# First rows of attention 1 made in the last shared batch, last third rows in a tile and banks of their own, dense products moved

## What was changed

Eight things change. The barrier `experts_done` of all engines goes. Statistics and shift of batch 0 for attention 1 are made by VectorE in the last shared batch, behind chunks 4 and 7, and ScalarE makes the rows of batch 0 right behind its last shared chunk; the matrix engine waits for `s_hid` and, before the first output, for `s_added`. The first rows of attention 1 are written to a tile of their own, `xn_late`. The third rows of the last batch go to `xn_late` too, are turned in banks 0 and 1, and so wait neither for `amax_done`, `x3_turned` nor `x3T_kept` of the batch before. Dense products: 14 and 5 are new around the first rows of the experts; 8 in place of 4 ahead of the last two third rows; 6 ahead of the wait for the last `x3T_kept` in place of 4 behind it; 9 in place of 16 ahead of the second all-row maximum; 6 in place of 4 in the last step of attention 0 that has them.

```diff
--- before.py
+++ after.py
@@ -258,6 +258,7 @@
     zeros = here("zeros", [P, C], F32)
     diag = here("diag", [P, KC, P], F32)
     y_back = nc.alloc_sbuf_tensor_at("y_back", [P, TILES, C], F32, offset=ring_at)
+    xn_late = nc.alloc_sbuf_tensor_at("xn_late", [P, TB, C], F32, offset=ring_at + 40 * 1024)
     xn3 = nc.alloc_sbuf_tensor_at("xn3", [P, TB, C], F32, offset=half_ring + 4 * 1024)
 
 
@@ -430,7 +431,6 @@
         end_phase(sp, "sorted_done", 4)
         for i in range(EARLY + 1, B):
             load_rows(i)
-        end_phase(sp, "experts_done")
 
 
         def store_out(i):
@@ -604,7 +604,6 @@
         gather(0)
         for i in range(EARLY):
             combine(i)
-        end_phase(pool, "experts_done")
 
         def attend1(s, _):
             if has(s + 3):
@@ -739,6 +738,8 @@
             ln = f"ln{2 * n}"
 
             def out_bank(b, half, odd):
+                if n == 1 and isinstance(b, int) and b == 0:
+                    pe.wait_ge(sem("s_added"), B)
                 apart(pe, ("at_pT", after(n, b + 1)),
                       (f"at_added{half}", after(n, b)))
                 if n == 0:
@@ -767,18 +768,22 @@
                 if n == 1:
                     keep_busy(0, 4)
                 at_least(pe, f"{ln}_done", f + 1)
+                rows = (xn, xn_late)[n]
                 for k in range(KC):
                     for j in range(TB):
-                        ins = pe.transpose(ps[:, k, j * P:(j + 1) * P], xn[:, j, k * P:(k + 1) * P], ident[:, :])
+                        ins = pe.transpose(ps[:, k, j * P:(j + 1) * P], rows[:, j, k * P:(k + 1) * P], ident[:, :])
                 ins.then_inc(sem("at_turned"), 1)
 
             def turn_third(g):
-                at_least(pe, "x3T_kept", g)
-                keep_busy(6, 4)
+                last = isinstance(g, int) and g == B - 1
+                rows, bank = (xn_late, 0) if last else (xn3, 6)
+                if not last:
+                    at_least(pe, "x3T_kept", g)
+                keep_busy(bank, 8 if isinstance(g, int) and g >= B - 2 else 4)
                 at_least(pe, "xn3_ready", g + 1)
                 for k in range(KC):
                     for j in range(TB):
-                        ins = pe.transpose(ps[:, 6 + k, j * P:(j + 1) * P], xn3[:, j, k * P:(k + 1) * P], ident[:, :])
+                        ins = pe.transpose(ps[:, bank + k, j * P:(j + 1) * P], rows[:, j, k * P:(k + 1) * P], ident[:, :])
                 ins.then_inc(sem("x3_turned"), 1)
 
             def step(s, odd):
@@ -793,7 +798,7 @@
                 if second:
                     pe.wait_ge(sem("turned_dve"), 3)
                 if n == 0 and s < B:
-                    keep_busy_early(0, 4)
+                    keep_busy_early(0, 4 if s < B - 1 else 6)
                 stages = [(turn_probs, b), (turn_rows, f)]
                 for turn, i in (stages if n == 0 else stages[::-1]):
                     if has(i):
@@ -974,7 +979,9 @@
             if not first:
                 down(g - 1, weights_at(g - 1))
 
+        keep_busy(7, 14)
         turn_rows(0)
+        keep_busy(7, 5)
         repeat(pe, SORTED - 1, expert_block)
         expert_block(SORTED - 1, more=False)
         turn_hidden(SORTED - 1, 0)
@@ -984,7 +991,7 @@
         pe.wait_ge(sem("piece_split"), 3 * (E + 2))
         for i in range(EARLY, B):
             shared_batch(i, 1)
-        end_phase(pe, "experts_done")
+        pe.wait_ge(sem("s_hid"), B * MC)
 
         attend(1)
 
@@ -995,8 +1002,8 @@
             pe.wait_ge(sem("max_found"), n + 1)
             pe.matmul(ps[:, 6, P:P + 1], ones_f[0:1, :], top_one[0:1, n:n + 1], start=True, stop=True).then_inc(sem("all_max_ready"), 1)
 
+        keep_busy(3, 6)
         pe.wait_ge(sem("x3T_kept"), B)
-        keep_busy(0, 4)
         all_rows_max(0)
         keep_busy(0, 10)
 
@@ -1020,7 +1027,7 @@
         pairs(pe, B, gate_and_up)
 
         pe.wait_ge(sem("h_made"), (M2 - 1) * B)
-        keep_busy(7, 16)
+        keep_busy(7, 9)
         all_rows_max(1)
         keep_busy(7, 12)
 
@@ -1082,7 +1089,7 @@
             at_least(act, "at_turned", after(n, i))
             at_least(act, f"ln{2 * n}_shift", i + 1)
             for j in range(TB):
-                ins = act.activation(xn[:, j, :], x_sb[:, ds(i * TB + j, 1), :].rearrange("p t c -> p (t c)"), ACT.Identity,
+                ins = act.activation((xn, xn_late)[n][:, j, :], x_sb[:, ds(i * TB + j, 1), :].rearrange("p t c -> p (t c)"), ACT.Identity,
                                      bias=shift[:, j:j + 1], scale=rstd[0][:, j:j + 1])
             ins.then_inc(sem(f"ln{2 * n}_done"), 1)
 
@@ -1132,7 +1139,8 @@
 
             def copy_third(g):
                 at_least(act, "x3_turned", g + 1)
-                act.copy(x3T[:, :, ds(g * SEQ, SEQ)], ps[:, 6:8, :]).then_inc(sem("x3T_kept"), 1)
+                bank = 0 if isinstance(g, int) and g == B - 1 else 6
+                act.copy(x3T[:, :, ds(g * SEQ, SEQ)], ps[:, bank:bank + 2, :]).then_inc(sem("x3T_kept"), 1)
 
             def step(s, odd):
                 f, b, h, g = s + 1, s, s - 1, s - 2
@@ -1176,10 +1184,12 @@
                         if has(f + 1):
                             first_rows(0, f + 1)
                     else:
+                        last = isinstance(h, int) and h == B - 1
                         at_least(act, "row_scales", h + 1)
-                        at_least(act, "amax_done", h)
-                        at_least(act, "x3_turned", h)
-                        normalised(h, xn3).then_inc(sem("xn3_ready"), 1)
+                        if not last:
+                            at_least(act, "amax_done", h)
+                            at_least(act, "x3_turned", h)
+                        normalised(h, xn_late if last else xn3).then_inc(sem("xn3_ready"), 1)
                 if n == 1 and has(g):
                     copy_third(g)
                 if n == 0 and isinstance(s, int) and s == B:
@@ -1191,8 +1201,6 @@
                     at_least(act, "logits_ps", h + 1)
                     act.copy(logits[:, ds(h * TB, TB), :], ps[:, 3, 0:TB * E].rearrange("p (j e) -> p j e", j=TB))\
                        .then_inc(sem("logits_kept"), 1)
-            if n == 1:
-                first_rows(1, 0)
             skewed(act, step, n)
             if n == 1:
                 copy_third(B - 1)
@@ -1254,7 +1262,7 @@
         end_phase(act, "sorted_done", 4)
         for i in range(EARLY, B):
             shared_batch(i, more=(i + 1 < B))
-        end_phase(act, "experts_done")
+        first_rows(1, 0)
 
         attend(1)
 
@@ -1469,7 +1477,8 @@
                     row_stats(b, ln_after, 1)
                 if n == 1 and has(h):
                     at_least(dve, "xn3_ready", h + 1)
-                    dve.tensor_reduce(amax[:, ds(h, 1)], xn3[:, :, :].rearrange("p j c -> p (j c)"), X, ALU.max,
+                    rows = xn_late if isinstance(h, int) and h == B - 1 else xn3
+                    dve.tensor_reduce(amax[:, ds(h, 1)], rows[:, :, :].rearrange("p j c -> p (j c)"), X, ALU.max,
                                       apply_absolute_value=True).then_inc(sem("amax_done"), 1)
 
             def step_and_weights(s, odd):
@@ -1490,8 +1499,6 @@
                     ins.then_inc(sem("down_diag"), 1)
 
             if n == 1:
-                first_stats(n, 0)
-                first_rows(n, 0)
                 first_stats(n, 1)
             skewed(dve, step_and_weights, n)
 
@@ -1573,6 +1580,10 @@
                     shared_rows_low(i + 1)
                 at_least(dve, "s_hi", n + 1)
                 dve.tensor_tensor(out=s_lo[m % 4][:, :], in0=here, in1=s_hi[m % 4][:, :].bitcast(F32), op=ALU.subtract).then_inc(sem("s_lo"), 1)
+                if isinstance(i, int) and i == B - 1 and m == 4:
+                    first_stats(1, 0)
+                if isinstance(i, int) and i == B - 1 and m == 7:
+                    first_rows(1, 0)
                 if isinstance(i, int) and i == 0 and m < 5:
                     (choose, count_up, place_experts, place_tokens, name_blocks)[m]()
 
@@ -1615,7 +1626,6 @@
         end_phase(dve, "sorted_done", 4)
         for i in range(EARLY, B):
             shared_batch(i, more=(i + 1 < B))
-        end_phase(dve, "experts_done")
 
         link(dve.tensor_scalar(clip_sig[:, :], clip_sig[:, :], 1.0 / QMAX, None, ALU.mult))
         attend(1)
```

## What the kernel has to compute

```python
def _act_fake_quant(x, clip_factor):
    scale = jax.nn.sigmoid(clip_factor) * jnp.max(jnp.abs(x)) / QMAX
    return jnp.clip(_ste_round(x / scale), -QMAX - 1.0, QMAX) * scale
...
x = x + _L0_xattn_ref(_layernorm(x, axis=-1), ctx_1024, ...)
x = x + _L0_ffn_ref(_layernorm(x, axis=-1), L0_ffn_w1s, L0_ffn_w2s, L0_ffn_w3s, L0_ffn_W1, ...)
x = x + _L1_xattn_ref(_layernorm(x, axis=-1), ctx_1024, ...)
x = x + _L1_ffn_ref(_layernorm(x, axis=-1), L1_ffn_clip_x, L1_ffn_clip_down, ...)
return x
```

## Baseline

| what | value |
| --- | --- |
| times of three runs | 1062.40, 1066.57, 1071.51 us |
| profiled execution: its time / its span | 1065.58 / 1064.0 us |
| mean granted TensorE clock | 0.966 of full speed |
| PE busy (matmul) | 981.3 us, 92% of the span |
| DVE, ACT, POOL busy | 529.7, 404.1, 454.2 us |
| chain that ended last | PE 79%, DVE 9%, ACT 5%, issue 4%, DMA 1% |

### One profiled run, no edit

The page is one execution under the profiler, slowest core; times in us unless marked ns, Lnnn a source line. Parts: engine busy times, 40 slices in busy tenths (PEclk is TensorE's granted clock), DMA queues, the critical chain, the costliest instruction groups (busy, mean ns, idle before and its releaser), DMA issues.

```text
span 1064.0 us, 18108 instructions
## 1 busy us (share of the span) xinstructions
PE 981.3 (92%) x5562; PEld 782.0 (73%) x5563; DVE 529.7 (50%) x1038; ACT 404.1 (38%) x675; POOL 454.2 (43%) x277
## 2 busy tenths in 40 slices
PE   6999999999999979999999999999899799877764
PEld 3668777887888868888888888888788667532243
DVE  2587864537533423323332333333246369749887
ACT  4433314332323222323323323323233357557495
POOL 3554430578200045631888483790077042125212
PEclk9999998999999989999999999999999879979989
DMA  9661011223200013220234231420032011100028
GB/s 305 191 213 41 40 60 40 86 93 138 99 20 0 20 44 110 69 108 25 86 126 148 106 101 69 148 69 25 21 94 65 0 40 60 60 0 1 0 32 127
DMA packets 49364, 81.95 MB, mean 77 GB/s; under 512 B 5552, under 2 KB 37296, under 8 KB 49328
## 3 DMA queue, kind: packets, MB, share of 16 engines
q0 software_dynamic: 14928, 43.52, 13.4%
q1 hardware_dynamic: 32192, 37.69, 10.9%
q10 hardware_dynamic: 2208, 0.28, 0.2%
HBM read 53.95 MB, written 26.48 MB: 76 GB/s over the span
## 4 chain that ended last, share of the span: by engine, by line
PE 79%; DVE 9%; ACT 5%; issue 4%; DMA 1%; DVEq 0%; PEldq 0%; PEld 0%; POOL 0%; ACTq 0%; SPq 0%; POOLq 0%
PE ps L927 21%; PE ps L888 16%; PE ps L954 11%; PE ps L664 10%; PE ps L899 6%; PE ps L935 3%; PE ps L813 3%; PE ps L655 2%; PE ps L660 1%; PE ps L772 1%; DVE stats L1327 1%; DVE s_lo L1575 1%; PE ps L942 1%; ACT h_all L1294 1%; PE ps L834 1%
## 5 line engine op out<-in xcount | busy, mean ns | idle before, releaser
L487 POOL TENSOR_TENSOR ring<-stage,ones_f 128x2048 fp32r<-128x2048 f32 x27 | 97.8, 3623 | 229.2 <-DVEq L129 112.8
L927 PE MATMUL ps<-ring,x_hi 128*128 x624 | 179.5, 409 | 2.5 <-DVE x_lo L1598 2.5
L888 PE MATMUL ps<-sx_hi,ring 128*128 128x512 f32 x512 | 169.3, 396 | 2.7 <-SPq L129 2.2
L1588 DVE TENSOR_TENSOR hid<-ps,gelu 128x512 f32<-128x512 f32 x78 | 53.9, 692 | 165.1 <-ACT gelu L1220 165.1
L927 PEld LDWEIGHTS ps<-ring,x_hi 128*128 128x128 f32 x624 | 113.2, 190 | 24.4 <-issue 3.0
L489 POOL TENSOR_TENSOR ring<-stage,ring 128x2048 fp32r<-128x2048 f32 x27 | 125.2, 4637 | 2.1
L954 PE MATMUL ps<-ring,hT_hi 128*128 x624 | 116.8, 288 | 1.2 <-DVE hT_lo L1592 1.2
L888 PEld LDWEIGHTS ps<-sx_hi,ring 128*128 128x128 f32 x512 | 96.5, 189 | 23.8 <-SPq L129 2.4
L1220 ACT ACTIVATE gelu<-ps 128x512 f32<-128x512 f32 x78 | 46.6, 598 | 176.1 <-PE ps L927 176.1
L888 PE MATMUL ps<-sx_lo,ring 128*128 128x512 f32 x256 | 101.0, 394 | 0.0
L1592 DVE TENSOR_TENSOR hT_lo<-ps,hT_hi 128x512 fp32r<-128x512 f32 x78 | 53.4, 686 | 94.9 <-ACT hT_hi L1225 94.9
(11 more groups left out here) (252 smaller groups left out, 1757.6 us busy)
## 6 DMA issues: line engine op xcount, KB each, us to landing
stage<-in_L_ffn_W_dram POOLq DMA_DIRECT2D x24, 1024.0 KB, 6.3
rows_dram<-zeros SPq DMA_DIRECT2D x1, 4992.0 KB, 16.6
xb<-rows_dram SPq DMA_DIRECT2D x39, 128.0 KB, 2.1
y_dram<-y_sb SPq DMA_DIRECT2D x39, 128.0 KB, 1.7
rowsT_dram<-xn2T SPq DMA_DIRECT2D x8, 512.0 KB, 2.6
sx<-rowsT_dram SPq DMA_DIRECT2D x8, 512.0 KB, 3.4
out_dram<-x_sb SPq DMA_DIRECT2D x7, 512.0 KB, 3.0
out_dram<-y_q POOLq DMA_DIRECT2D x7, 512.0 KB, 6.1
```

Of the source, the lines that this page charges most:

```text
L487: pool.tensor_tensor(out=hi, in0=stage[:, n, :], in1=ones_f[:, 0:1].to_broadcast([P, PIECE]), op=ALU.mult).then_inc(sem("hi_split"), 1)
L888: ins = pe.matmul(ps[:, 2 * q + m % 2, :], shared_piece(buf, q, part, k, m * P, P), xs[:, k, :], start=(k == 0 and part == 0 and xs is sx_ ...
L927: ins = pe.matmul(ps[:, 2 * half + u, :], xs[:, k, :], ring_flat[:, ds(w + at, HALF)], start=(k == 0 and xs is x_hi and part == 0), stop=( ...
L1588: dve.tensor_tensor(out=hid[half][:, :], in0=ps[:, 2 * half + 1, :], in1=gelu[half][:, :], op=ALU.mult).then_inc(sem(f"hid{half}"), 1)
```

## A guess before measuring

The prediction took TensorE as the bound, standing still or at half clock where the change acts. Terms of 10.5 + 4.5 + 1 + 1.8 = 17.8 us saved gave 1048.8 us, range 1042 to 1057.

## Measured

The kernel now needs 1.2% less time.

Four runs of the changed kernel took 1052.79 to 1055.04 us, median 1053.79. The kernel before had a median of 1067.22 in four runs (1062.40 to 1071.51). The ratio is 0.9876 (95% interval 0.9832 to 0.992), so the change saves some 13 us, with an interval of 9 to 18 us. The profiled executions differ by 12.3 us in their spans, 1064.0 to 1051.7.

What follows compares the result with a forecast made beforehand.

Steps and rivals of the forecast that it cites:

- the clock at the entry into attention 1: Entry into attention 1: without the long idle the clock stays near full, 4 us; with the earlier start 10.5 us.
- The start of attention 1 comes 6.4 us earlier: Entry into attention 1: early first rows let transposes start near 840 us, not 846.45, so 6.4 us leave the path.
- some 2 us more of VectorE's work would fit in the last shared batch: Last shared batch: some 2 us of work added to VectorE fits its idle time.
- Exponential and table load still queue behind the second rows: First step of attention 1: scores end 9 us earlier, but this queue remains, so the clock counts only 4 us.
- Tile and banks of their own: End of attention 1: they remove the last rows' 3.14 us wait; 4.5 us, though the clock may still fall just before.
- Seven dense products fewer ahead of the second maximum: Ahead of the second all-row maximum: seven fewer of sixteen dense products that took 4.95 us give 1 us.
- Clock kept up at the experts' start: Experts' start: filling the idle keeps up a clock that was 0.60 over 7 us; 1.8 us after 1 us delay.
- The strongest way to the other side: First steps of attention 1: low clock reaches them, 12.3 us each instead of some 8.6, eating the early start; 1068 us.

Runs made afterwards that it cites:

- the kernel with more dense products: Changed kernel with 9 dense products, not 4, ahead of attention 1's second rows and 9 more ahead of its first turn of probabilities: 1051.06 us, ratio 0.9869.
- the entry undone: Changed kernel with the five-engine barrier back and statistics and first rows of batch 0 made behind it: 1059.93 us, ratio 0.9949 against the kernel before.

## Afterwards

### Why the prediction was right and one step of it was wrong

The prediction was 1048.8 us with a range of 1042 to 1057; measured were 1053.79. The direction and most terms held. The forecast saving of 17.8 us was 12.3 in the profiled pair. One step, the clock at the entry into attention 1, was 5.6 us short, as much as all that is missing; the other differences (0.3, 1.3 and 0.2 us more, 1.7 less) cancel.

The main cause of the measured gain is that the first rows of attention 1 are ready when the last shared product ends. With those rows made late again and no barrier the kernel took 1058.06 us, with rows late and barrier 1059.93, against 1053.79. The second cause, of nearly the same size in the profiled pair, is the separate tile and banks of the last rows for the last layer; with them shared again it took 1056.53 us. Without the early rows TensorE starts attention 1 some 7 us behind the last shared addition; with them, 0.68 us.

- *The start of attention 1 comes 6.4 us earlier, the first scores 9 us earlier.* Measured 6.6 and 9.2 us, counted from the last shared addition. Right. The expectation that some 2 us more of VectorE's work would fit in the last shared batch was right as well: from its first rows' high part to the addition it took 38.60 us before and 38.62 after.
- *The clock should stay near full, and that is worth 4 us; 10.5 in all at the entry.* This is the step that failed. The prediction let 6.4 us leave the path and added 4 for a clock that stays up (the two make 10.4, it wrote 10.5); the clock fell anyway. The entry was worth 4.9 us in the profiled pair and 6.1 by the medians of the kernel with rows late and barrier. From the first to the eighth scores the kernel before took 61.78 us and the changed one 66.06, so 4.3 of the 9.2 us were given back, 1.1 of them to ScalarE's queue (next point) and the rest at the low clock. The three steps that grew took 10.87, 10.53 and 10.02 us (8.47, 10.35 and 8.51 before), and the clock was 0.50 from 849 to 862 us and again from 866 to 872. The stretch at half clock was not removed with the long idle time; it moved behind the first scores. With nine dense products ahead of the second rows and nine ahead of the first probabilities, filling idle gaps of 1.3 and 1.8 us, the first of these steps fell to 9.43 us, its last part from 5.83 us at clock 0.50 to 3.19 at 1.00, and yet the clock went low three times. So the low clock costs time there (shown), and filling those gaps doesn't hold it (shown); what does bring it down in these steps stays open.
- *Exponential and table load still queue behind the second rows.* That they do is seen: rows to 846.03, table load of 1.28 us, exponential at 847.35, probabilities turned at 848.99. The Trainium skill, "ScalarE: Activation LUTs", section "What ACT_TABLE_LOAD costs", gives about 1283 ns for the load, and the trace agrees; it adds about 1380 ns of drain, and no such gap is seen here, since the load starts 0.02 us behind the rows and the exponential 0.02 us behind the load. The probabilities were turned 5.04 us behind the first scores, 3.98 before: so the queue made 1.1 of the 2.4 us by which this first step grew, and the other 1.3 us came behind the turn (5.83 against 4.49), at clock 0.50. With only the barrier put back the load began 0.8 us behind the first scores in place of 2.1, and the turn was 3.98 us behind them again.
- *Tile and banks of their own, 4.5 us at the end of attention 1.* Measured 4.8 us (23.72 to 18.95 from the last scores to the maximum). Right, and for the reason given: with tile and banks shared again and all else as changed, the wait of 3.14 us for ScalarE's copy came back and this stage took 25.04 us. That the clock was 1.00 from 924 to 929 us, where before it was 0.50 to 0.59 from 926 to 942, is part of the gain and stood in the forecast only as a risk.
- *Seven dense products fewer ahead of the second maximum, 1 us.* Right: the row maximum was ready at 1009.79 and its transpose started at 1011.05 before, 1.26 us later; now at 998.90 and 998.95. Not counted was another 1.1 us ahead of it, between the first maximum and those dense products (67.53 to 66.41 us): the last layer now begins with the clock at 1.00, where it was 0.82 in the six microseconds from 942. In the kernel with rows late and no barrier it was 0.85 to 0.87 from 941 to 953 us and this part took 68.04 us; in all other variants it took 66.4.
- *Clock kept up at the experts' start, 1.8 us.* On the spot it was 1.7 (14.73 to 13.01 us), and 1.9 when the dense products were taken out again. In the profiled pair it was lost later: behind an unchanged gap of 2.2 us at 768 us the clock fell to 0.57 and the shared batch took 1.54 us longer. In six of eight profiles (before, changed and six variants), among them four with the same dense products, the clock held behind the same gap, so these products alone don't bring the fall about. As both falls came with them, a link isn't ruled out.
- *The strongest way to the other side: the low clock reaches the first steps, which then last 12.3 us each, 1068 us.* The mechanism came true; the price was too high. It is some 19 us above the forecast, and the three steps that grew took 4.1 us more together. The 12.3 us is the time from the second batch's row transposes to the third's; from scores to scores that step took 10.35 us before, and steps at half clock took 10.0 to 10.9 now.

The barrier deserves a word, as its removal stands first among the changes. Put back alone, with the rows still early, it delayed the first transposes by 1.5 us, and the time was 1051.66 us, no longer than without it: the second rows hang on the last shared addition in both cases (5.13 us behind it with the barrier, 4.87 without).

### What to carry to other kernels

At the border of two stages, look for the chain of small operations that ends last, and make its first links in idle time of the stage before; the barrier over it may cost nothing. Judge such a gain a few steps later than where it appears: here 9.2 us at the first scores were 4.9 at the eighth. Where a shared buffer is reused for the last time, a second buffer for that one use takes a whole turn of waiting off the path, and dense products added to keep the clock up should be counted as work wherever their engine isn't waiting anyway: nine of them ahead of the first probabilities held these up by 1.3 us.

### What the runs showed of the hardware

The mean clock is not the same from one execution of a kernel to the next: four runs of the kernel with the barrier back had 0.982, 0.977, 0.977 and 0.967, with 1047.64, 1051.03, 1052.29 and 1058.87 us. Nor do kernels that are alike in a stretch meet the same clock there. TensorE's gap of 2.2 us behind the expert blocks is alike in all eight profiles; behind it the granted clock fell in two (the changed kernel, 0.57 from 770 to 774 us, and the one with the barrier back), which cost 1.5 us each time, and held at 1.00 in the other six. The Trainium skill, "TensorE: Matmul & The Clock Gate", section "What's actually happening", says of a kernel's start that one and the same kernel runs a different number of its matmuls at the low clock from run to run. The four mean clocks above agree with that in kind, not for the start alone; single falls were traced once for each kernel.

The clock also fell without idle time ahead of it: in the kernel with more dense products TensorE was busy for 5.95 of 6.00 us at 1.00 (843 to 849 us) and then ran at 0.57 over the next eight microseconds, in which it was busy throughout. It doesn't fall at once in idle time either: with the entry undone TensorE did nothing but dense products (0.81 us) between 839.1 and 844 us, at clock 1.00, and nothing at all from 844 to 846.4, where the mean clock was 0.61.
